# A transformer tower on one core: layer norms scaled on ScalarE, strided loads cut into single steps, and a new timetable

## The chip, the cores and the metric

The kernel runs on one core of one Trainium2 chip. The core has a matrix engine (TensorE, PE in the profile), a vector engine (VectorE, DVE), an activation engine (ScalarE, ACT), a general engine (GpSimd, POOL) and a queue that starts transfers (SyncE, SP). The metric is the device time of one execution in microseconds (us), the median of several.

## The reference, cut to what matters

128 sequences of 128 tokens, 256 features. Token embedding with a layer norm, attention with 16 heads and relative positions, and a gated feed-forward layer:

```python
x = word_emb[ids] + pos + type_emb[types]
h = (x - mean(x)) * rsqrt(var(x) + 1e-12) * gamma + beta
n = layernorm(h)                               # (h - mean) / sqrt(var + 1e-5)
q, k, v = n @ Wq, n @ Wk, n @ Wv               # 16 heads of 16
rel = clip(l - m, -64, 64) + 64
logits = (q k^T + q . Ek[rel] + k . Eq[rel] + Eq[rel] . Ek[rel]) / sqrt(16)
a = softmax(logits)
h = h + a @ v + sum_m a[l, m] Ev[rel[l, m]]
n = layernorm(h); p = n shifted by one token
r = sigmoid((mu_r n + (1 - mu_r) p) @ Wr^T)
k = relu((mu_k n + (1 - mu_k) p) @ Wk^T) ** 2
h = h + r * (k @ Wv^T)
```

## The kernel before

The 128 sequences are worked in 32 groups of four. A group is cut into some sixty named steps (`stats1`, `relq`, `logits`, ...), some of them with an index (16 chunks of `relq` and of `relk`, 16 heads in `logits`). The dictionary `TIMETABLE` gives each step a first time, a distance between its indices and their number. The time of a step of group g is 30 g + first + distance x index; `program` sorts all steps of all groups by that time, and every engine runs its own steps in this order, in a strict queue. So the timetable holds no durations: it is an order, written by hand, with steps of three or four groups interleaved. Semaphores make each step wait for its inputs and for its PSUM bank (`place`, `left`).

One group passes these stages. The words are gathered (`gather`, POOL), position and type are added, the mean and variance are taken on DVE (`stats0`), POOL forms the inverse root in two instructions (`root0`, function `inverse_root`), DVE normalises four rows of 256 (`apply0`, helper `normalise`, L740), POOL scales and offsets (`gamma`, `beta`). The second norm follows the same way: `stats1`, `root1`, `apply1`. PE turns the rows (`turn1`), forms the k and q products, ACT and DVE split them into three bf16 parts (`k_first`, `k_left`, ... ), and SP writes them to DRAM and loads them back as slots (`k_load`, `q_load`, `kc_load`; each one step that issues six transfers in a row).

PE then runs 16 chunks of `relq` (L956) and 16 of `relk` (L968). Each chunk fills a bank that ACT or DVE must empty into the tiles `rq` and `rk`: ACT takes the chunks listed in `RQ_ON_SCALAR` (12 of 16) and `RK_ON_SCALAR` (10 of 16), DVE the others (L795, L802). `logits` (L983 and a transpose of `rk`, L895) begins when all of `rk` is out of PSUM; DVE adds `rq` and takes the row maximum (L815), POOL subtracts it (`centre`, L537), PE turns the result (`probT`, L895), ACT takes the exponential (`exp_out`, L627), PE weighs the values (`weigh` L1007, `turn`, `weigh_rel` L1029). The relative part goes through DRAM (`weigh_rel_out`, `orel_load`) before DVE adds it (`combine`, L838). POOL adds the residual, the third norm follows (`stats2`, `root2`, `apply2`), then `turn2`, the mixing, `gate`, `key`, `value`, and `store`.

`normalise` before computes (row - mean) * root on DVE with two scalars per partition:

```python
vec.tensor_scalar(dst[:, b * D:(b + 1) * D], src[:, b * D:(b + 1) * D],
                  mv[kind][:, 2 * b:2 * b + 1], rstd[kind][:, b:b + 1], ALU.subtract, ALU.mult)
```

Of the kernel before, what the change touches and what calls it, by code (L numbers as in the profile page):

```python
# [36 lines left out]
NPART = 3  # L37
SLOTS = 6
# [10 lines left out]
    fetch=(-50.8, 0, 1),  # L49
    gather=(-51.3, 4.2, 4),  # L50
    position=(-32.4, 0, 1),
    type=(-34.6, 0, 1),
    stats0=(-30.5, 0, 1),
    root0=(-32.4, 0, 1),
    apply0=(-30.0, 0, 1),
    gamma=(-30.8, 0, 1),
    beta=(-30.2, 0, 1),
    stats1=(-28.7, 0, 1),
    root1=(-23.2, 0, 1),
    apply1=(-25.5, 0, 1),  # L60
    turn1=(-23.9, 0.1, 2),
    turn1_out=(-24.0, 0.1, 2),
    k=(-21.8, 2.0, 2),
    k_first=(-22.3, 1.2, 2),
    k_left=(-21.6, 1.8, 2),
    k_second=(-21.5, 2.7, 2),
    k_third=(-20.8, 1.7, 2),
    k_turn=(-19.8, 1.3, 2),
    k_load=(-15.3, 0, 1),
    q_load=(-5.3, 0, 1),  # L70
    kc_load=(-3.3, 0, 1),
    q=(-19.4, 4.6, 2),
    q_first=(-16.5, 3.4, 2),
    q_left=(-15.9, 3.0, 2),
    q_second=(-13.4, 3.6, 2),
    q_third=(-14.3, 1.8, 2),
    relq=(2.5, 0.1, 16),
    relk=(5.0, 0.1, 16),
    v=(4.8, 0.9, 2),
    v_out=(5.6, 0.1, 2),  # L80
    logits=(8.4, 1, 16),
    centre=(9.4, 1, 16),
    probT=(11.9, 1, 16),
    exp_out=(13.3, 1, 16),
    weigh=(17.9, 4, 4),
    weigh_out=(19.4, 4, 4),
    turn=(19.4, 4, 4),
    turn_out=(18.9, 4, 4),
    weigh_rel=(32.3, 0.4, 4),
    weigh_rel_out=(32.1, 0.6, 4),  # L90
    orel_load=(36.0, 0, 1),
    combine=(37.8, 0, 1),
    residual=(38.9, 0, 1),
    stats2=(45.2, 0, 1),
    root2=(46.2, 0, 1),
    apply2=(47.2, 0, 1),
    turn2=(49.8, 0.8, 2),
    turn2_out=(51.5, 0.6, 2),
    mix_r=(49.5, 0, 1),
    scale_k=(53.3, 0, 1),  # L100
    mix_k=(50.9, 0, 1),
    gate=(53.0, 0.4, 2),
    gate_out=(54.6, 2.1, 2),
    key=(54.2, 3.0, 2),
    key_out=(58.3, 1.7, 2),
    square=(59.0, 1.5, 2),
    value=(60.2, 1.4, 2),
    value_out=(60.1, 3.1, 2),
    store=(57.6, 0, 1))
# [11 lines left out]
def tower_kernel(nc, ids, types, word, pos, typ, gamma, beta, wq, wk, wv, eq, ek, ev,  # L121
                 wr_t, wk_t, wv_t, mu_r, mu_k, out):
    ctx = ExitStack()
    with ctx:
        def sb(name, shape, dt=fp32):
            return ctx.enter_context(nc.sbuf_tensor(name, shape, dt))

        def sem(name):
            return ctx.enter_context(nc.semaphore(name))
# [4 lines left out]
        qs = sb("qs", [P, HB * S], bf16)  # L134
# [39 lines left out]
        rstd = [sb(f"rstd{i}", [P, GB]) for i in range(3)]  # L174
        mx = sb("mx", [P, HB])
# [67 lines left out]
        rstd_ready = [sem(f"rstd_ready{i}") for i in range(3)]  # L243
        normed = [sem(f"normed{i}") for i in range(3)]
# [11 lines left out]
        kc_in = sem("kc_in")  # L256
# [79 lines left out]
        def _(sp):  # L336
# [54 lines left out]
            def parts_to_slots(g, dram, slots, k_side, out_done, in_done):  # L391

                row = TOK * H // CT
                for e in range(CT):
                    sp.wait_ge(out_done[e], 16 * (g + 1))
                    for base, n, q0, dq, k0, dk in reversed(BLOCKS):
                        first, step = (k0, dk) if k_side else (q0, dq)
                        sp.dma_start(slots[base * HD:(base + n) * HD, e * row:(e + 1) * row],
                                     bass.AP(dram.tensor, (first * D + e * P) * TOK,
                                             [[row, HD], [step * D * TOK, n], [1, row]])).then_inc(in_done, 16)  # L400
# [10 lines left out]
            def k_load(g):  # L411
                if past(g):
                    through(g - 1, "relq", NRC - 1)
                parts_to_slots(g, k_dram, ks, True, k_out, k_in)

            def k_turn(g, e):
                if e == 0 and past(g):
                    sp.wait_ge(kc_in, 16 * SLOTS * g)
# [53 lines left out]
        def _(pool):  # L472
# [79 lines left out]
        def _(act):  # L552
# [126 lines left out]
            steps = dict(turn1_out=turn1_out, q_first=q_first, q_second=q_second, k_first=k_first, k_second=k_second, k_turn=k_turn,  # L679
# [5 lines left out]
        def _(dve):  # L685
# [183 lines left out]
            def value_out(g, i):  # L869
# [18 lines left out]
        def _(pe):  # L888
# [83 lines left out]
            def logits(g, u):  # L972

                if u == 0:
                    pe.wait_ge(kc_in, 16 * SLOTS * (g + 1))
                    for bank, n in left("relk", g, range(NRC)):
                        pe.wait_ge(empty[bank], n)
                bank, n = place("logits", g, u)
                pe.wait_ge(empty[bank], n)
                for b in range(GB):  # L980
                    n = GB * u + b
                    dst = ps[bank][:, b * S:(b + 1) * S]
                    mm(dst, qs4[0:KR, u, :, b], kc4[0:KR, u, b, :], start=True, stop=False)  # L983
                    ins = transpose(dst, rk3[:, n, :], start=False, stop=True)
                ins.then_inc(full[bank], 1)
# [115 lines left out]
```

## Time and profile before

| what | value |
|---|---|
| median of 3 runs | 2261.17 us (2252.32 to 2262.85) |
| the profiled execution | 2250.37 us, span of its instructions 2248.5 us |
| granted TensorE clock, mean | 0.969 of full speed |
| busy: PE, DVE, ACT, POOL | 2035.6, 1674.7, 1335.1, 1174.0 us |
| instructions traced | 74721 |

The span runs from the first to the last instruction; the 1.9 us around it belong to the execution's own time. Busy shares are averages over the 32 groups; a bound is read from the waits inside one group's period.

### The profile page before, as it was taken

What the parts mean: (1) busy time and instruction counts of PE and PEld (TensorE: products, weight loads), DVE (VectorE), ACT (ScalarE), POOL (GpSimd) and SP (SyncE); (2) the same over time, 40 slices, a digit from 0 to 9 for tenths busy, and PEclk for the clock granted to TensorE, in tenths of its full rate; (3) what the DMA queues carried; (4) which work ended last, traced back from release to release, by engine and by line L of the source; (5) the groups of instructions that cost most, each with busy time, mean ns of one, the idle gap of its engine ahead of it and who ended that gap; (6) DMA issues with size and microseconds to landing.
All of it is one profiled execution on the core that took longest, in us unless ns stands there. A gap on an engine that the chain in (4) does not pass through costs nothing.

```text
span 2248.5 us, 74721 instructions
## 1 busy us (share of the span) xinstructions
PE 2035.6 (91%) x29954; PEld 1656.0 (74%) x29954; DVE 1674.7 (74%) x6555; ACT 1335.1 (59%) x2306; POOL 1174.0 (52%) x1097
## 2 busy tenths in 40 slices
PE   2889999999989999999999999999989999999985
PEld 0777777777777777777777877777777777777773
DVE  5577778777778877787777778877778787778662
ACT  3556555665656666566665656666556665656652
POOL 4555466544465544565554565645465555556330
PEclk9899999999999999999999999999999999999997
DMA  4766676565666565666565766565676566665621
GB/s 135 167 148 144 131 159 151 137 154 131 142 156 146 140 144 141 149 144 153 134 154 131 161 153 148 143 150 145 138 161 151 135 157 142 139 167 137 153 52 48
DMA packets 279810, 318.78 MB, mean 142 GB/s; under 512 B 160378, under 2 KB 252714, under 8 KB 260906
## 3 DMA queue, kind: packets, MB, share of 16 engines
q1 hardware_dynamic: 273322, 297.22, 57.7%
q0 software_dynamic: 6144, 16.79, 2.7%
q8 instruction: 239, 3.92, 0.8%
q14 instruction: 105, 0.86, 0.1%
HBM read 187.99 MB, written 125.85 MB: 140 GB/s over the span
## 4 chain that ended last, share of the span: by engine, by line
PE 68%; DVE 13%; issue 9%; ACT 4%; DMA 3%; POOL 2%; SPq 1%; DVEq 0%; POOLq 0%; ACTq 0%
PE ps L914 15%; PE ps L895 14%; PE ps L907 11%; PE ps L1029 8%; PE ps L956 7%; PE ps L1007 5%; PE ps L968 5%; DVE rq L815 4%; DVE mrows L740 3%; PE ps L983 3%; DVE parts L777 2%; ACT kparts L559 2%; POOL rq L537 1%; DVE ps L772 1%; DMA o_dram<-xrk 1%
## 5 line engine op out<-in xcount | busy, mean ns | idle before, releaser
L537 POOL TENSOR_TENSOR rq<-rq,mx 128x512 f32<-128x512 f32 x512 | 552.3, 1091 | 164.1 <-DVE mx L815 158.4
L815 DVE CUSTOM_DVE_ANT_0 rq<-ps,rq 128x128 f32<-128x128 f32 x2048 | 466.2, 283 | 30.8 <-PE ps L895 27.4
L627 ACT ACTIVATE rk<-ps 128x512 f32<-128x512 f32 x512 | 323.8, 650 | 252.8 <-PE ps L895 250.2
L500 POOL DMA_INDIRECT rows<-in_word,idt x128 | 154.4, 1206 | 515.3 <-DMA tyt<-in_types 286.5
L895 PE MATMUL ps<-ident,rk 128*128 128x128 f32 x2048 | 406.0, 278 | 0.0
L983 PE MATMUL ps<-kc,qs 96*128 96x128 bf16 x2048 | 380.5, 222 | 8.1 <-issue 5.1
L895 PE MATMUL ps<-ident,rq 128*128 128x128 f32 x2048 | 307.5, 275 | 17.0 <-ACT rk L627 11.4
L895 PEld LDWEIGHTS ps<-ident,rk 128*128 128x128 f32 x2048 | 294.0, 144 | 33.3 <-issue 29.4
L983 PEld LDWEIGHTS ps<-kc,qs 96*128 96x128 bf16 x2048 | 231.5, 114 | 70.5 <-issue 67.9
L895 PEld LDWEIGHTS ps<-ident,rq 128*128 128x128 f32 x2048 | 237.1, 141 | 54.9 <-POOL rq L537 34.5
L559 ACT ACTIVATE rq<-ps 128x512 f32<-128x512 f32 x384 | 206.2, 602 | 104.1 <-PE ps L956 103.9
L1029 PE MATMUL ps<-rk,avt 128*16 128x64 f32 x8192 | 198.4, 253 | 54.3 <-issue 54.1
L1029 PEld LDWEIGHTS ps<-rk,avt 128*16 128x16 f32 x8192 | 164.4, 107 | 74.5 <-issue 69.0
L559 ACT ACTIVATE parts<-ps 128x512 bf16<-128x512 f32 x256 | 150.7, 591 | 108.8 <-DVE ps L772 56.2
L956 PE MATMUL ps<-ks,eqw 99*128 99x64 bf16 x4096 | 169.4, 201 | 47.3 <-issue 32.8
L956 PEld LDWEIGHTS ps<-ks,eqw 99*128 99x128 bf16 x4096 | 148.5, 103 | 74.5 <-issue 57.7
L559 ACT ACTIVATE xrk<-ps 128x512 f32<-128x512 f32 x128 | 77.4, 605 | 208.1 <-PE ps L1029 207.6
L795 DVE COPY rq<-ps 128x512 f32<-128x512 f32 x128 | 83.8, 689 | 155.9 <-PE ps L956 155.8
L559 ACT ACTIVATE rk<-ps 128x512 f32<-128x512 f32 x320 | 166.9, 607 | 48.0 <-PE ps L968 48.0
L802 DVE COPY rk<-ps 128x512 f32<-128x512 f32 x192 | 129.7, 690 | 84.6 <-PE ps L968 83.4
L815 DVE DVE_READ_ACCUMULATOR2_ANT mx<- 128x1 f32 x2048 | 165.2, 81 | 0.4
L1007 PE MATMUL ps<-rk,vx 128*17 128x128 f32 x4096 | 144.0, 280 | 21.8 <-DVE ot L825 21.8
(83 smaller groups left out, 3898.4 us busy)
## 6 DMA issues: line engine op xcount, KB each, us to landing
o_dram<-xrk SPq DMA_DIRECT2D x128, 256.0 KB, 4.0
k_dram<-parts SPq DMA_DIRECT2D x64, 384.0 KB, 2.5
kc_dram<-kparts SPq DMA_DIRECT2D x64, 384.0 KB, 2.7
ks<-k_dram SPq DMA_DIRECT2D x64, 384.0 KB
q_dram<-parts SPq DMA_DIRECT2D x64, 384.0 KB, 7.0
qs<-q_dram SPq DMA_DIRECT2D x64, 384.0 KB, 5.3
kc<-kc_dram SPq DMA_DIRECT2D x64, 384.0 KB, 10.0
ks<-k_dram SPq DMA_DIRECT2D x64, 256.0 KB
```

Source lines behind the costliest of these rows:

```text
L500: gps.indirect_dma_start(rows[:, b * D:(b + 1) * D], None, word, bass.IndirectOffsetOnAxis(ap=idt[:, b:b + 1], axis=0)).then_inc(words_in, 16)
L537: gps.tensor_tensor(part, part, mx[:, GB * u:GB * (u + 1)].unsqueeze(2).broadcast_to([P, GB, S]), ALU.subtract).then_inc(centred, 1)
L559: return nc.scalar.activation(dst, src, ACT.Copy)
L627: nc.scalar.activation(pt5[:, u].rearrange("p x b y -> p b x y"), ps[bank][:, :].rearrange("p (b x y) -> p b x y", b=GB, y=2), ACT.Exp, sc ...
L815: ins = vec.tensor_tensor_reduce(out=rq3[:, n, :], in0=ps[bank][:, b * S:(b + 1) * S], in1=rq3[:, n, :], scale=1.0, scalar=LOWEST, op0=ALU ...
L895: return mm(dst, src, ident[:, :], is_transpose=True, **kw)
L907: ins = mm(dst[:, :], w[:, c * D + e * P:c * D + (e + 1) * P], src(c), start=c == 0, stop=c == CT - 1)
L914: ins = mm(dst[:, n * D:(n + 1) * D], src(c, 2 * i + n), w[:, c * D:(c + 1) * D], start=c == 0, stop=c == CT - 1)
L956: ins = mm(ps[bank][:, i * HB:(i + 1) * HB], eqw[0:KR1, S - 1 - m:TW - m], ks4[0:KR1, :, m, :], start=True, stop=True)
L983: mm(dst, qs4[0:KR, u, :, b], kc4[0:KR, u, b, :], start=True, stop=False)
L1007: ins = mm(ps[bank][32 * j:32 * j + VW, b * S:(b + 1) * S], vx4[:, b, hd, :], pt5[:, hd, :, b, :], start=True, stop=True, tile_position=(0 ...
L1029: ins = mm(ps[bank][32 * j:32 * j + HD, i * HB:(i + 1) * HB], avt[:, (S - 1 - l) * HD:(S - l) * HD], pt5[:, :, l // 2, :, l % 2], start=Tr ...
```

## The change

1. `normalise` moves from DVE to ACT: `Identity(root * row + shift)`, with scale and bias read per partition. The steps `apply0`, `apply1`, `apply2` are now ACT's.
2. `inverse_root` on POOL gets two more instructions of 128 x 4, `shift = -(mean * root)`, each waiting for the one before.
3. `k_load`, `q_load`, `kc_load` become six steps each of one transfer; a `q_load` or `kc_load` of the first eight heads waits only for `logits` of head 7 of the group before, and `logits` waits for each half of `kc` apart.
4. ACT empties 8 chunks of `relq` (was 12) and 11 of `relk` (was 10).
5. Every time of the timetable, and the order of the banks, is set anew.

The core of the diff:

```diff
-    root0=(-32.4, 0, 1),
-    apply0=(-30.0, 0, 1),
+    root0=(-32.2, 0, 1),
+    apply0=(-29.3, 0, 1),
...
-    stats1=(-28.7, 0, 1),
-    root1=(-23.2, 0, 1),
-    apply1=(-25.5, 0, 1),
+    stats1=(-28.4, 0, 1),
+    root1=(-24.4, 0, 1),
+    apply1=(-27.6, 0, 1),
...
-    k_load=(-15.3, 0, 1),
-    q_load=(-5.3, 0, 1),
-    kc_load=(-3.3, 0, 1),
+    k_load=(-15.9, 1.5, 6),
+    q_load=(-6.2, 0.5, 6),
+    kc_load=(-3.4, 2.2, 6),
...
-RK_BANK = (1, 5, 4, 0, 3, 2)
-RQ_BANK = (3, 1, 2, 0)
-RK_ON_SCALAR = (0, 2, 3, 5, 6, 9, 11, 13, 14, 15)
-RQ_ON_SCALAR = (0, 1, 2, 3, 4, 5, 6, 7, 10, 11, 12, 14)
+RK_BANK = (5, 4, 2, 3, 1, 0)
+RQ_BANK = (1, 2, 3, 0)
+RK_ON_SCALAR = (1, 2, 3, 5, 7, 9, 11, 12, 13, 14, 15)
+RQ_ON_SCALAR = (0, 1, 5, 7, 9, 11, 13, 14)
...
+            def parts_to_slots(g, i, dram, slots, k_side, out_done, in_done):
...
             def q_load(g, i):
                 if past(g):
-                    through(g - 1, "logits", H - 1)
+                    through(g - 1, "logits", H // CT * (i // len(BLOCKS) + 1) - 1)
...
                 gps.tensor_tensor(rstd[kind][:, :], rstd[kind][:, :], neghalf[:, :], ALU.pow).then_inc(rstd_ready[kind], 1)
+                pool.wait_ge(rstd_ready[kind], g + 1)
+                gps.tensor_tensor(shift[kind][:, :], mv[kind][:, 0::2], rstd[kind][:, :], ALU.mult).then_inc(shifted[kind], 1)
+                pool.wait_ge(shifted[kind], g + 1)
+                gps.tensor_scalar(shift[kind][:, :], shift[kind][:, :], -1.0, None, ALU.mult).then_inc(shift_ready[kind], 1)
...
+            def normalise(kind, g, src, dst):
+                act.wait_ge(shift_ready[kind], g + 1)
+                apart(act)
+                for b in range(GB):
+                    nc.scalar.activation(dst[:, b * D:(b + 1) * D], src[:, b * D:(b + 1) * D], ACT.Identity,
+                                         bias=shift[kind][:, b:b + 1], scale=rstd[kind][:, b:b + 1]).then_inc(normed[kind], 1)
...
-                    pe.wait_ge(kc_in, 16 * SLOTS * (g + 1))
+                if u % (H // CT) == 0:
+                    pe.wait_ge(kc_in[u // (H // CT)], 16 * SLOTS // CT * (g + 1))
```

What the two tables say, sorted, for the part of a period between `turn` of one group's last four heads and `logits` of the next group, and for the end of the period. Steps marked ' belong to a group other than the one whose `relq` and `relk` run.

```
PE before    turn3' value1' weigh_rel0' relq0-2 weigh_rel1' relq3-6 weigh_rel2' relq7-10 weigh_rel3' relq11-15 v0
             relk0-7 v1 relk8-10 turn1_0' relk11 turn1_1' relk12-15 k0' logits0 logits1 k1' logits2 q0' logits3 probT0
PE after     turn3' value1' relq0 weigh_rel0' relq1 weigh_rel1' relq2 weigh_rel2' weigh_rel3' relq3-4 v0 relq5-15
             relk0-15 v1 turn1_0' turn1_1' logits0 k0' k1' logits1 logits2 q0' logits3 logits4 probT0
ACT before   weigh_out3' weigh_rel_out0' relq (3) weigh_rel_out1' ... relk (10), v_out, turn1_out between them
ACT after    weigh_out3' apply0' relq0 weigh_rel_out0' relq1 weigh_rel_out1-3' apply1' relq (6) v_out0 relk (11) v_out1
DVE before   turn_out2' stats0' apply0' value_out0' turn_out3' stats1' value_out1' relq (4) apply1' relk (6) combine'
DVE after    turn_out2' stats0' stats1' turn_out3' value_out0' value_out1' relq (8) relk (5) combine' k_left0' logits0
SP before    store' (waits for value_out1') weigh_rel_out0-3' orel_load' fetch'
SP after     kc_load2 store' (waits for value_out1') fetch' weigh_rel_out0-3' orel_load' kc_load3-5
POOL before  gather0' residual' centre0-3 gather1' ... centre15 position' root0' gamma' beta' root1'
POOL after   gather0-2' residual' gather3' centre0-4 root2' centre5-8 position' centre9-15 root0' gamma' beta' root1'
PE's end     before: probT14 weigh2 probT15 key1' turn2 weigh3 value0' turn3
             after:  key0' probT13 probT14 turn2 probT15 key1' weigh3 value0' turn3
```

## Rows read from the trace of the kernel before

**Rows 1.** The page: busy us (share of the span) of each engine.

```profile
PE 2035.6 (91%) x29954; PEld 1656.0 (74%) x29954; DVE 1674.7 (74%) x6555; ACT 1335.1 (59%) x2306; POOL 1174.0 (52%) x1097
```

**Rows 2.** The page: the chain that ended last, shares of the span by engine.

```profile
PE 68%; DVE 13%; issue 9%; ACT 4%; DMA 3%; POOL 2%; SPq 1%; DVEq 0%; POOLq 0%; ACTq 0%
```

**Rows 3.** One line (L833, once a group): duration min/median/max ns, first and last start.

```profile
L833 DVE RECIPROCAL rden<-ot x32: 543/545/547, 141.6 to 2202.7; 128x64 f32<-128x64 f32 x32
```

**Rows 4.** Two stretches: length, busy of PE PEld DVE ACT POOL, granted clock, DMA.

```profile
1000.31:1026.59 26.28, 23.74 (x553) 20.16 (x552) 17.19 (x34) 15.73 (x31) 7.03 (x7) 0.94 0.54 119
1026.59:1067.60 41.01, 39.50 (x384) 31.47 (x385) 35.08 (x172) 25.64 (x42) 29.42 (x28) 1.00 0.69 165
```

**Rows 5.** The timeline of PE, same period: start us, us, what, [idle before].

```profile
1000.31 0.60 PE L895 MATMUL ps<-ident,pv 128*128 128x128 f32 x4
...
1002.57 1.41 PE L1029 MATMUL ps<-rk,avt 128*16 128x64 f32 x64
...
1008.49 0.26 PE L1029 MATMUL ps<-rk,avt 128*16 128x64 f32 x1 [2.38 <-issue]
1008.69 1.89 PE L956 MATMUL ps<-ks,eqw 99*128 99x64 bf16 x32
...
1012.19 1.13 PE L956 MATMUL ps<-ks,eqw 99*128 99x64 bf16 x32
...
1024.47 1.96 PE L907 MATMUL ps<-normT,w_k 128*128 128x512 f32 x4
1026.59 0.22 PE L983 MATMUL ps<-kc,qs 96*128 96x128 bf16 x1 [0.16 <-issue]
...
1036.10 0.63 PE L895 MATMUL ps<-ident,rq 128*128 128x128 f32 x4 [0.83 <-ACT rk L627]
...
1063.49 0.60 PE L895 MATMUL ps<-ident,pv 128*128 128x128 f32 x4
1064.72 1.12 PE L1007 MATMUL ps<-rk,vx 128*17 128x128 f32 x32 [0.63 <-DVE ot L825]
...
1067.60 0.60 PE L895 MATMUL ps<-ident,pv 128*128 128x128 f32 x4
```

**Rows 6.** The timeline of ACT, same period.

```profile
1009.33 2.06 ACT L559 ACTIVATE rq<-ps 128x512 f32<-128x512 f32 x4
```

**Rows 7.** The timeline of DVE, same period.

```profile
1000.52 2.34 DVE L740 TENSOR_SCALAR rows<-rows,mv,rstd 128x256 f32<-128x256 f32 x4 [1.60 <-POOL rstd L489]
...
1025.56 2.05 DVE L838 TENSOR_TENSOR h<-ot,orel 128x512 f32<-128x512 f32 x2 [0.60 <-DMA orel<-o_dram]
```

**Rows 8.** The timeline of POOL, same period: the roots of two norms.

```profile
1008.86 1.04 POOL L489 TENSOR_TENSOR rstd<-rstd,neghalf 128x4 f32<-128x4 f32 x1
...
1066.73 1.05 POOL L489 TENSOR_TENSOR rstd<-rstd,neghalf 128x4 f32<-128x4 f32 x1
```

**Rows 9.** The timeline of SP, same period.

```profile
1009.78 0.40 SPq L464 DMA_DIRECT2D out<-h  x1
1010.37 7.22 SPq L446 DMA_DIRECT2D o_dram<-xrk  x4
1021.34 1.79 SPq L457 DMA_DIRECT2D orel<-o_dram  x4
```

**Rows 10.** Instructions by line and form: busy us, mean ns | idle before, releasers.

```profile
L740 DVE TENSOR_SCALAR mrows<-h,mv,rstd 128x256 f32<-128x256 f32 x128 | 90.6, 767 | 1.6 <-POOL rstd L489 1.6
...
L740 DVE TENSOR_SCALAR rows<-hid,mv,rstd 128x256 f32<-128x256 f32 x128 | 44.0, 408 | 1.6 <-POOL rstd L489 1.6
L649 ACT ACTIVATE xrk<-ps,mur 128x512 f32<-128x512 f32 x64 | 44.7, 699 | 0.0
...
L559 ACT ACTIVATE mixT<-ps 128x512 f32<-128x512 f32 x64 | 38.0, 594 | 18.3 <-PE ps L895 18.3
...
L487 POOL TENSOR_SCALAR rstd<-mv 128x4 f32<-128x4 f32 x96 | 22.0, 229 | 223.7 <-DVE mv L735 223.7
...
L554 ACT ACT_TABLE_LOAD x1 | 1.3, 1283 | 0.7 <-PEq L1091 0.7
```

More of the change, by code:

```diff
@@ L48 @@
 TIMETABLE = dict(
[L49 to L53, printed above, removed]
-    root0=(-32.4, 0, 1),
-    apply0=(-30.0, 0, 1),
-    gamma=(-30.8, 0, 1),
-    beta=(-30.2, 0, 1),
-    stats1=(-28.7, 0, 1),
-    root1=(-23.2, 0, 1),
-    apply1=(-25.5, 0, 1),
[L61 to L66, printed above, removed]
@@ L67 @@
-    k_third=(-20.8, 1.7, 2),
-    k_turn=(-19.8, 1.3, 2),
-    k_load=(-15.3, 0, 1),
-    q_load=(-5.3, 0, 1),
-    kc_load=(-3.3, 0, 1),
[L72 to L109, printed above, removed]
+    fetch=(-58.3, 0, 1),
+    gather=(-51.3, 0.6, 4),
+    position=(-39.1, 0, 1),
+    type=(-32.9, 0, 1),
+    stats0=(-32.0, 0, 1),
+    root0=(-32.2, 0, 1),
+    apply0=(-29.3, 0, 1),
+    gamma=(-31.1, 0, 1),
+    beta=(-30.2, 0, 1),
+    stats1=(-28.4, 0, 1),
+    root1=(-24.4, 0, 1),
+    apply1=(-27.6, 0, 1),
+    turn1=(-23.0, 0.4, 2),
+    turn1_out=(-21.8, 0.2, 2),
@@ new lines @@
+    k=(-20.8, 0.7, 2),
+    k_first=(-21.6, 2.6, 2),
+    k_left=(-21.3, 0.9, 2),
+    k_second=(-21.5, 3.6, 2),
+    k_third=(-20.8, 1.7, 2),
+    k_turn=(-17.8, 2.4, 2),
+    k_load=(-15.9, 1.5, 6),
+    q_load=(-6.2, 0.5, 6),
+    kc_load=(-3.4, 2.2, 6),
+    q=(-18.6, 4.6, 2),
+    q_first=(-15.4, 1.6, 2),
+    q_left=(-16.0, 3.7, 2),
+    q_second=(-15.0, 4.3, 2),
+    q_third=(-15.4, 5.0, 2),
+    relq=(1.9, 0.15, 16),
+    relk=(4.3, 0.15, 16),
+    v=(2.6, 4.1, 2),
+    v_out=(4.1, 3.6, 2),
@@ new lines @@
+    logits=(9.1, 1, 16),
+    centre=(12.0, 1, 16),
+    probT=(13.1, 1, 16),
+    exp_out=(13.8, 1, 16),
+    weigh=(18.0, 4, 4),
+    weigh_out=(18.4, 4, 4),
+    turn=(19.6, 4, 4),
+    turn_out=(19.6, 4, 4),
+    weigh_rel=(32.0, 0.1, 4),
+    weigh_rel_out=(32.0, 0.1, 4),
+    orel_load=(33.1, 0, 1),
+    combine=(38.6, 0, 1),
+    residual=(40.3, 0, 1),
+    stats2=(43.2, 0, 1),
+    root2=(46.4, 0, 1),
+    apply2=(49.2, 0, 1),
+    turn2=(50.1, 1.6, 2),
+    turn2_out=(51.0, 1.0, 2),
+    mix_r=(51.6, 0, 1),
@@ L110 @@
+    scale_k=(54.7, 0, 1),
+    mix_k=(53.6, 0, 1),
+    gate=(54.5, 0.6, 2),
+    gate_out=(54.7, 1.8, 2),
+    key=(56.0, 3.3, 2),
+    key_out=(56.5, 3.3, 2),
+    square=(58.3, 1.7, 2),
+    value=(60.9, 0.8, 2),
+    value_out=(61.7, 0.3, 2),
+    store=(61.3, 0, 1))
 PRODUCT_BANK = dict(turn1=(6, 0), k=(7, 6), q=(0, 7), v=(6, 7),
                     turn2=(6, 7), gate=(6, 7), key=(6, 7), value=(6, 7))
-RK_BANK = (1, 5, 4, 0, 3, 2)
-RQ_BANK = (3, 1, 2, 0)
-RK_ON_SCALAR = (0, 2, 3, 5, 6, 9, 11, 13, 14, 15)
@@ L174, in tower_kernel @@
         rstd = [sb(f"rstd{i}", [P, GB]) for i in range(3)]
+        shift = [sb(f"shift{i}", [P, GB]) for i in range(3)]
         mx = sb("mx", [P, HB])
@@ L243, in tower_kernel @@
         rstd_ready = [sem(f"rstd_ready{i}") for i in range(3)]
+        shifted = [sem(f"shifted{i}") for i in range(3)]
+        shift_ready = [sem(f"shift_ready{i}") for i in range(3)]
         normed = [sem(f"normed{i}") for i in range(3)]
@@ L255, in tower_kernel @@
         kc_out = [sem(f"kc_out{e}") for e in range(CT)]
-        kc_in = sem("kc_in")
+        kc_in = [sem(f"kc_in{e}") for e in range(CT)]
         centred = sem("centred")
@@ L389, in parts_to_dram @@
                              parts3[:, :, e * TOK:(e + 1) * TOK]).then_inc(out_done[e], 16)
-            def parts_to_slots(g, dram, slots, k_side, out_done, in_done):
+            def parts_to_slots(g, i, dram, slots, k_side, out_done, in_done):
                 row = TOK * H // CT
[L394 to L400, printed above, removed]
+                e, (base, n, q0, dq, k0, dk) = i // len(BLOCKS), BLOCKS[-1 - i % len(BLOCKS)]
+                first, step = (k0, dk) if k_side else (q0, dq)
+                sp.wait_ge(out_done[e], 16 * (g + 1))
+                apart(sp)
+                sp.dma_start(slots[base * HD:(base + n) * HD, e * row:(e + 1) * row],
+                             bass.AP(dram.tensor, (first * D + e * P) * TOK,
+                                     [[row, HD], [step * D * TOK, n], [1, row]])).then_inc(in_done, 16)
             def through(g, name, arg):
@@ L409, in k_third, with k_load @@
                 parts_to_dram(g, e, k_dram, "k", k_out, k_in)
-            def k_load(g):
+            def k_load(g, i):
                 if past(g):
                     through(g - 1, "relq", NRC - 1)
-                parts_to_slots(g, k_dram, ks, True, k_out, k_in)
+                parts_to_slots(g, i, k_dram, ks, True, k_out, k_in)
             def k_turn(g, e):
-                if e == 0 and past(g):
-                    sp.wait_ge(kc_in, 16 * SLOTS * g)
+                if past(g):
+                    sp.wait_ge(kc_in[e], 16 * SLOTS // CT * g)
                     apart(sp)
@@ L426, in q_third, with q_load, kc_load @@
                 parts_to_dram(g, e, q_dram, "q", q_out, q_in)
-            def q_load(g):
+            def q_load(g, i):
                 if past(g):
-                    through(g - 1, "logits", H - 1)
-                parts_to_slots(g, q_dram, qs, False, q_out, q_in)
-            def kc_load(g):
+                    through(g - 1, "logits", H // CT * (i // len(BLOCKS) + 1) - 1)
+                parts_to_slots(g, i, q_dram, qs, False, q_out, q_in)
+            def kc_load(g, i):
                 if past(g):
-                    through(g - 1, "logits", H - 1)
-                parts_to_slots(g, kc_dram, kc, True, kc_out, kc_in)
+                    through(g - 1, "logits", H // CT * (i // len(BLOCKS) + 1) - 1)
+                parts_to_slots(g, i, kc_dram, kc, True, kc_out, kc_in[i // len(BLOCKS)])
             def weigh_rel_out(g, c):
@@ L486, in inverse_root @@
                 apart(pool)
+                if past(g):
+                    pool.wait_ge(normed[kind], GB * g)
+                    apart(pool)
                 gps.tensor_scalar(rstd[kind][:, :], mv[kind][:, 1::2], EPS[kind], None, ALU.add).then_inc(eps_added[kind], 1)
@@ L559, in copy, with apply0, apply1, apply2 @@
                 return nc.scalar.activation(dst, src, ACT.Copy)
+            def normalise(kind, g, src, dst):
[4 more added lines that the diff above has]
+                                         bias=shift[kind][:, b:b + 1], scale=rstd[kind][:, b:b + 1]).then_inc(normed[kind], 1)
+            def apply0(g):
+                normalise(0, g, rows, rows)
+            def apply1(g):
+                normalise(1, g, h[g % 3], rows)
+            def apply2(g):
+                if past(g):
+                    act.wait_ge(result, 2 * g)
+                normalise(2, g, h2, mrows)
             def turned(c):
@@ L677, in square @@
                 nc.scalar.activation(t, t, ACT.Square).then_inc(squared, 1)
-            steps = dict(turn1_out=turn1_out, q_first=q_first, q_second=q_second, k_first=k_first, k_second=k_second, k_turn=k_turn,
+            steps = dict(apply0=apply0, apply1=apply1, apply2=apply2, turn1_out=turn1_out, q_first=q_first, q_second=q_second, k_first=k_first, k_second=k_second, k_turn=k_turn,
                                v_out=v_out, relq=relq, relk=relk, exp_out=exp_out, weigh_out=weigh_out,
@@ L757, in stats0 @@
                 statistics(0, g, rows, x_ready, 1)
-            def apply0(g):
-                normalise(0, g, rows, rows)
             def stats1(g):
                 statistics(1, g, h[g % 3], h_ready, 2)
-            def apply1(g):
-                normalise(1, g, h[g % 3], rows)
             def left_over(g, e, i, use):
@@ L879, in value_out @@
                    .then_inc(result, 1)
-            steps = dict(type=type_, stats0=stats0, apply0=apply0, stats1=stats1, apply1=apply1, q_left=q_left, q_third=q_third,
+            steps = dict(type=type_, stats0=stats0, stats1=stats1, q_left=q_left, q_third=q_third,
                                k_left=k_left, k_third=k_third, relq=relq, relk=relk, logits=logits, turn_out=turn_out,
-                               combine=combine, stats2=stats2, apply2=apply2,
+                               combine=combine, stats2=stats2,
                                mix_r=mix_r, mix_k=mix_k, value_out=value_out)
```

10 lines of the change are left out of this document (2 added, 8 removed).

## The prediction

> **What bounds the kernel now.** I read the page first. PE is busy for 91% of the span, DVE 74%, ACT 59%, POOL 52% [rows 1]; the chain that ended last lies on PE for 68% and on DVE for 13%, and 9% of it is "issue", an engine waiting for nothing that the profile shows [rows 2]. So PE's strict order sets the time, and the question is where PE waits. A line that runs once a group gives the period: (2202.7 - 141.6) / 31 = 66.5 us [rows 3]. I then took one period, 67.3 us, apart into two stretches, T being the start of the last `turn` of a group, at 1000.31 [rows 4, 5].
>
> The first stretch, T to the first `logits`, is 26.28 us. PE is busy for 23.74 of it, ACT for 15.73, and the granted clock is 0.94. The reader is to see one PE stall of 2.38 us there, inside `weigh_rel`, put down to "issue" [rows 5]. This is the part with the smallest matmuls. After the stall, 32 matmuls of `relq` take 1.89 us, and 1.13 us a little later [rows 5]: the clock fell after the stall (to 1.2 of 2.4 GHz in part, as the mean of 0.94 says), so a stall there costs about 1 us more than its own length. The second stretch, `logits` to the next `turn`, is 41.01 us with PE busy for 39.50 at full clock. Its visible waits are 0.83 us for ACT's exponential and 0.63 us for DVE's `turn_out` [rows 5].
>
> **The change part by part.**
>
> *Normalising on ACT.* Removed from DVE: 12 instructions a group. Undisturbed they take 408 ns, but those of `apply2`, which run while POOL runs `centre`, take 767 ns on average [rows 10]. Added on ACT: 12 instructions of 128x256 with two per-partition operands, a form that the trace lacks. The nearest rows are a copy of 128x512 at 594 ns and the same with one such operand at 699 ns [rows 10], so an operand costs 105 ns. Bounds: below, half of 594, 0.30 us; above, as if 256 columns cost what 512 do, 594 + 210 = 0.80 us. I take 0.5, about the middle of the two, since part of the 594 goes with the columns. Four are 2.0 us, between 1.2 and 3.2.
>
> The rows thus say that the move is nearly even: four `apply2` instructions cost DVE 3.1 us, and would cost ACT 2.0. The Trainium skill, ScalarE: Activation LUTs, section Rules for kernel authors, speaks against it: adds and multiplies belong on VectorE. By that rule all 12 instructions lose, and with that page's 186 + 0.833 x 256 + 2 x 93 = 585 ns, an estimate, against 408 ns the loss would be 12 x 0.177 = 2.1 us a group, 66 us if all lay on the path; no run here shows the 585 yet.
>
> *Two more POOL instructions for each root.* Each is 128x4; the nearest row, the add of the same size, takes 229 ns [rows 10]; with its semaphore hop I take 0.3 us, so 0.6 us later release. Below: nothing, where ACT arrives later than the release. Above: 1.04 us each, as the power takes [rows 8].
>
> *The late chain in the first stretch.* `apply0'`, `gamma'`, `beta'`, `stats1'`, `root1'`, `apply1'` hang on each other. Before, `apply0'` ended at 1002.86 (T + 2.55) [rows 7] and `root1'` at 1009.90 (T + 9.6) [rows 8], 7.05 us later. In the new order `turn2` stands before `probT15`, `key1'`, `weigh3`, `value0'` on PE, not just before `weigh3` and `value0'`. From the start of `turn2`, `root0` ended 4.29 us later (1067.78 [rows 8] less 1063.49 [rows 5]); with 0.6 that is 4.9. From `turn2` to T were 4.1 us [rows 5]; with `key1'` (1.96, as `k`) and `probT15` and without the 0.63 wait they are about 5.8. So `apply0'` can start at T - 0.9 and ends at T + 1.1, and `root1'` releases `apply1'` at T + 1.1 + 7.05 + 0.6 = T + 8.8. Queued behind `apply1'` on ACT are six `relq`, eleven `relk` and `v_out0`; PE waits for those.
>
> *The first stretch, new.* `weigh_rel` starts at T + 2.26 [rows 5]. Four parts of 1.41 are 5.6, three `relq` chunks 0.85 (a quarter of 1.13 each), one stall of 2.38 as before: T + 11.1. ACT empties the last part by T + 11.8, three microseconds after `apply1'` was released, so that wait costs nothing; its cover is `weigh_rel`. Then ACT alone: 2.0 for `apply1'` and 18 emptyings at 0.515 (2.06 for four [rows 6]), 9.3: T + 23.1. PE meanwhile has less to do. `relk15` waits for the bank of `relk9`, which ACT empties five before the end (T + 20.5); then come `v1` and `turn1`, 3.1 us, so `logits0` is at T + 23.7. Before it was at T + 26.28, but with `k0` ahead of it, now behind: 1.96 go to the second stretch. Net -2.6 + 2.0 = -0.6 us.
>
> *DVE there.* It now waits in `stats1'` ahead of `turn_out3'` and both `value_out'`, and has three more `relq` and one `relk` less, each about 0.69 at most. `store'` waits for `value_out1'` as before (T + 9.5 [rows 9]); I put it at T + 10.2, and `fetch'` is now between it and the `weigh_rel_out'` transfers, 0.8 us on SP. These were issued over 7.22 us and `orel` began to load at 1021.34 [rows 9], so `combine` could start only at T + 25.25, on its DMA wait [rows 7]. In the new order all four are ready when SP comes: issued by T + 13.5, and with the 3.7 us from the end of the issue to `orel` (1021.34 - 1017.59) and 4.2 to `combine` [rows 7, 9] it starts at about T + 21.5. That is 3.7 us earlier, while `logits0` comes 2.6 earlier.
>
> *The second stretch, new.* `key1'` between `turn2` and `weigh3` covers the 0.63 wait for `turn_out`. Of the 0.83 wait I give back half, 0.4, since `exp_out0` now stands before the second `k_turn` on ACT. POOL issues three gathers before `residual'`, so `centre0` is about as late as PE's `probT0`: +0.2. Sum -0.85.
>
> *The loads.* The same 18 transfers, in other places of SP's queue. Those of `kc` for heads 8 to 15 go behind `orel_load'`, at about T + 19, and are wanted by `logits8`, some 15 us later; nothing. Cover gone, they would stop PE at `logits8`.
>
> **Sum.** -0.6 - 0.85 = -1.45 us a period, times 31 = -45, plus 1 for a longer tail (three more instructions' latency after the last `stats2`). The profiled execution took 2250.37 us, so 2206; the median of the runs stands 10.8 above that execution, so 2217, or -2%.
>
> **The rivals.** About 0.5%, 11 us, can be told from no change.
>
> (A) The forecast, 2190 to 2249: 0.42.
>
> (B) PE's stall goes too. `v0` now breaks the run of small matmuls earlier, and later PE waits for ACT anyway. For it: the stall needs a dense stretch. Against it: four `weigh_rel` parts now stand closer. Without 2.38 a period: 2217 - 74 = 2143. Chance 0.14, below 2190.
>
> (C) No change. ACT's instruction costs 0.8: `apply1'` takes 3.2, +1.2 a period, 2254. For it: ACT is the line that sets the first stretch. Against it: half the columns. The Trainium skill's rule above points this way. Chance 0.16.
>
> (D) Slower. Place: ACT's queue at `apply1'`. If `root1'` releases later than T + 11.8, all of `relq` waits with it, microsecond for microsecond; from T + 13.25 the gain is gone. For it: five engines' steps hang on `apply0'`, which stands behind `weigh_out3'`, and DVE blocks in `stats1'`. Against it: a margin of 3 us. At T + 15 the line ends 3.2 later: 2217 + 99 = 2316. Two stalls instead of one add 74 as well, 2291. Chance 0.25, above 2272.
>
> (E) `Identity` makes ACT switch tables. The trace has one load of 1.283 us for all its functions [rows 10], and `Identity` is not among them. In and out at `apply0'` and `apply1'`: 5.1 us, 2217 + 159 = 2376. Chance 0.03. The same page, section Table sets: the hidden batching unit, puts identity in every set, which would make it nothing.
>
> The predicted time is A's, 2217. Below 2130 lies about half of B, above 2312 about 0.1 of D and E: the range is 2130 to 2312, and A's own is 2190 to 2249. Faster 0.56, same 0.16, slower 0.28.
>
> **What would show it.** The new ACT instruction near 0.5 us; `logits0` 23 to 24 us after `turn3'`; ACT without idle time from `apply1'` to `relk15`; `combine` no longer waiting for its DMA when `relk` ends; no wait for `turn_out` before `weigh3`; one table load. Wrong it is if ACT waits at `apply1'` for `root1'`, if PE's "issue" stalls double, or if `probT0` waits long for `centre0`.

## The result and the profile after

The changed kernel took 2165.61 us (2160.86 to 2168.45, 6 runs) beside 2259.57 for the kernel before: ratio 0.9609, 95% interval 0.9572 to 0.9647. It is faster, by 94 us where 42 were forecast. Run again later ("changed, again" in the table below) it took 2164.43 us and the kernel before 2237.65, 73 us apart: the kernel before moves by some 20 us from one set of runs to the next, the changed one by 1. The span of the profiled executions fell from 2248.5 to 2162.7 us.

The page gives the engines' busy times; DVE lost 174 us of work, ACT gained 134, PE lost 17 [rows 1].

```profile
PE 2018.9 (93%) x29954; PEld 1641.9 (76%) x29954; DVE 1500.5 (69%) x6267; ACT 1469.2 (68%) x2594; POOL 1168.4 (54%) x1289
```

The same period as before in PE's timeline. T is 1020.34 here.

```profile
1020.34 0.60 PE L910 MATMUL ps<-ident,pv 128*128 128x128 f32 x4
...
1022.84 1.42 PE L1045 MATMUL ps<-rk,avt 128*16 128x64 f32 x64
...
1026.21 2.64 PE L1045 MATMUL ps<-rk,avt 128*16 128x64 f32 x128
...
1031.08 3.26 PE L971 MATMUL ps<-ks,eqw 99*128 99x64 bf16 x88
1034.18 4.59 PE L983 MATMUL ps<-qs,ekw 96*128 96x64 bf16 x128
...
1041.30 0.22 PE L999 MATMUL ps<-kc,qs 96*128 96x128 bf16 x1
...
1083.86 0.60 PE L910 MATMUL ps<-ident,pv 128*128 128x128 f32 x4
```

Nothing interrupts `weigh_rel` (L1045): the 2.38 us of "issue" [rows 5] are not there, although its last two parts now stand directly behind each other. `logits` starts at T + 21.0; the forecast was T + 23.7. The table of waits says how general that is. Its columns are who waited for what, us in total, times, longest. First the kernel before:

```profile
PE ps L1029 <- issue: 54.1, 34, 3.3
PE ps L956 <- issue: 32.8, 23, 3.6
...
PE ps L1007 <- DVE ot L825: 21.8, 32, 2.4
...
PE ps L895 <- ACT rk L627: 11.4, 31, 0.8
```

and the changed kernel:

```profile
PE ps L910 <- POOL rq L547: 15.0, 30, 1.8
PE ps L999 <- DVE mx L833: 14.1, 21, 1.2
PE ps L929 <- ACT xrk L706: 10.8, 32, 1.3
...
PE ps L1045 <- issue: 9.0, 10, 3.8
...
PE ps L971 <- issue: 3.0, 4, 1.0
```

The issue waits of `weigh_rel` and `relq` fell from 86.9 to 12.0 us, by 75 us while the span fell by 86. That the one made the other is for the experiments to show. The granted clock rose from 0.969 to 0.988.

What differs around that place is the traffic. The windows give, for six microseconds each, PE's busy time and, in the last three columns, the granted clock, the DMA share and GB/s. Before, T being 1000.3:

```profile
994.30:1000.30 6.00, 5.38 (x52) 3.69 (x50) 3.26 (x12) 3.89 (x7) 1.10 (x2) 1.00 1.04 199
1000.30:1006.30 6.00, 5.81 (x164) 4.93 (x163) 4.86 (x8) 2.06 (x4) 4.84 (x5) 1.00 0.86 160
1006.30:1012.30 6.00, 3.81 (x101) 3.38 (x101) 2.88 (x10) 2.60 (x5) 2.20 (x3) 0.72 0.27 88
```

and after, T being 1020.3:

```profile
1014.30:1020.30 6.00, 5.69 (x53) 3.74 (x52) 2.08 (x9) 4.62 (x10) 1.71 (x4) 1.00 0.36 64
1020.30:1026.30 6.00, 6.00 (x171) 5.22 (x173) 1.39 (x4) 3.09 (x7) 5.09 (x4) 1.00 0.01 3
1026.30:1032.30 6.00, 6.00 (x188) 5.47 (x189) 5.68 (x14) 4.31 (x9) 1.71 (x4) 1.00 0.27 90
```

Before, the transfer engines were full until some 5 us after T. After, they stand idle there. SyncE's own timeline shows why. Before, q was issued from T - 12.4 and all of kc from T - 8.4:

```profile
987.92 3.86 SPq L398 DMA_DIRECT2D qs<-q_dram  x6
991.89 3.60 SPq L398 DMA_DIRECT2D kc<-kc_dram  x6
```

After, q is issued from T - 17.9, half of kc from T - 11.9, and the other half only at T + 20.3:

```profile
1002.47 5.79 SPq L401 DMA_DIRECT2D qs<-q_dram  x6
1008.45 1.89 SPq L401 DMA_DIRECT2D kc<-kc_dram  x3
1029.81 0.40 SPq L467 DMA_DIRECT2D out<-h  x1
...
1031.93 3.68 SPq L449 DMA_DIRECT2D o_dram<-xrk  x4
1038.74 1.72 SPq L460 DMA_DIRECT2D orel<-o_dram  x4
1040.64 1.90 SPq L401 DMA_DIRECT2D kc<-kc_dram  x3
```

Instructions come by such transfers too. The page of the kernel before has two queues of them (packets, MB, share of the engines):

```profile
q8 instruction: 239, 3.92, 0.8%
q14 instruction: 105, 0.86, 0.1%
```

PE has 59908 of the 74721 instructions, about the share that q8 has of the bytes, so I read q8 as PE's. In the packet records of the trace before, PE has 56 issue waits over 0.25 us; each of the 56 ends 1.2 to 2.0 us after the end of the last q8 packet, and ahead of each of the 15 over 2.2 us the other queues had kept the 16 engines full (share 0.99 or more in each microsecond) from 6 to 1 us before it. Three of them (wait's start, us; start of the last q8 packet against it; resumption after that packet's end; share of the engines in the six microseconds before the wait and the two after its start):

```
869.15 2.22  q8 -0.42  resumes +1.27   1.02 1.02 1.01 1.02 1.02 0.70 | 0.10 0.00
1006.11 2.38  q8 -0.35  resumes +1.40   1.02 1.02 1.02 1.03 1.02 0.67 | 0.01 0.00
1676.59 3.61  q8 +0.75  resumes +1.47   1.00 1.02 1.02 1.02 1.03 0.98 | 0.60 0.04
```

In these three the packet starts as the data drain; in others of the 15 it starts while the engines are still full. The changed kernel shows the other side: of its 16 such waits, ten came after six microseconds without any data. They lasted 0.26 to 0.96 us, and each ended 1.2 to 1.5 us after a packet's end. So in these steps PE is close to outrunning its packets even with idle engines, and traffic makes it worse.

Hence the **load theory**: PE's stalls are its instruction packets held up behind data, and the places of the loads decide. Its rivals: the **norm theory** (the gain is DVE's relief), and the **order theory** (the new order of PE's dense steps keeps it from stalling, as the prediction's rival B had it).

### The profile page after: what moved, and what is told of

Same layout as the page of the kernel before. It is cut to its first block and busy times, and to the rows that moved or that the text cites. A ratio compares the mean times of both kernels' runs of the same rounds, so it can differ in the third digit from the quotient of the medians.

```text
span 2162.7 us, 76204 instructions
## 1 busy us (share of the span) xinstructions
PE 2018.9 (93%) x29954; PEld 1641.9 (76%) x29954; DVE 1500.5 (69%) x6267; ACT 1469.2 (68%) x2594; POOL 1168.4 (54%) x1289
## 5 line engine op out<-in xcount | busy, mean ns | idle before, releaser
L547 POOL TENSOR_TENSOR rq<-rq,mx 128x512 f32<-128x512 f32 x512 | 531.6, 1063 | 120.8 <-DVE mx L833 120.0
L833 DVE CUSTOM_DVE_ANT_0 rq<-ps,rq 128x128 f32<-128x128 f32 x2048 | 455.7, 284 | 19.6 <-PE ps L910 18.2
L510 POOL DMA_INDIRECT rows<-in_word,idt x128 | 146.8, 1147 | 444.1 <-PE ps L910 367.8
L760 DVE BATCH_NORM_STATS2 bn<-hid 128x6 f32<-128x256 f32 x128 | 48.2, 420 | 255.5 <-POOL hid L539 255.5
L1045 PE MATMUL ps<-rk,avt 128*16 128x64 f32 x8192 | 178.9, 244 | 9.2 <-issue 9.0
L813 DVE COPY rq<-ps 128x512 f32<-128x512 f32 x256 | 161.9, 684 | 35.5 <-PE ps L971 31.0
L569 ACT ACTIVATE rq<-ps 128x512 f32<-128x512 f32 x256 | 145.3, 597 | 58.2 <-PE ps L971 56.4
L1045 PEld LDWEIGHTS ps<-rk,avt 128*16 128x16 f32 x8192 | 155.8, 102 | 17.7 <-issue 12.4
L856 DVE TENSOR_TENSOR h<-ot,orel 128x512 f32<-128x512 f32 x64 | 64.9, 1055 | 149.9 <-DMA orel<-o_dram 149.9
L833 DVE DVE_READ_ACCUMULATOR2_ANT mx<- 128x1 f32 x2048 | 167.2, 82 | 0.0
L493 POOL TENSOR_SCALAR rstd<-mv 128x4 f32<-128x4 f32 x96 | 21.7, 226 | 246.4 <-DVE mv L766 243.7
```

The costliest lines, as they stand in the source:

```text
L510: gps.indirect_dma_start(rows[:, b * D:(b + 1) * D], None, word, bass.IndirectOffsetOnAxis(ap=idt[:, b:b + 1], axis=0)).then_inc(words_in, 16)
L547: gps.tensor_tensor(part, part, mx[:, GB * u:GB * (u + 1)].unsqueeze(2).broadcast_to([P, GB, S]), ALU.subtract).then_inc(centred, 1)
L813: vec.tensor_copy(rq3[:, :, RC * c:RC * (c + 1)], ps[bank][:, :].rearrange("p (m n) -> p n m", n=HB)).then_inc(empty[bank], 1)
L833: ins = vec.tensor_tensor_reduce(out=rq3[:, n, :], in0=ps[bank][:, b * S:(b + 1) * S], in1=rq3[:, n, :], scale=1.0, scalar=LOWEST, op0=ALU ...
L856: vec.tensor_tensor(h2[:, TOK * i:TOK * (i + 1)].rearrange("p (b h d) -> p b h d", b=2, d=HD), ot4[:, pair, :, 0:HD], orel4[:, pair, :, :] ...
L1045: ins = mm(ps[bank][32 * j:32 * j + HD, i * HB:(i + 1) * HB], avt[:, (S - 1 - l) * HD:(S - l) * HD], pt5[:, :, l // 2, :, l % 2], start=Tr ...
```

## The experiments

All ratios are to the kernel before, run on the same chip beside each. For the table, the starts of the last `turn` and of the first `logits` matmul of each group were taken from the timeline and averaged over 24 middle groups (over 24 others near them, the period of the kernel before comes out between 66.96 and 67.58). "Issue" is the sum of PE's issue waits on `weigh_rel` and `relq`.

| run | ratio (interval) | period us | T to `logits` | rest | issue us |
|---|---|---|---|---|---|
| before | 1 | 67.29 | 26.66 | 40.63 | 86.9 |
| changed | 0.9609 (0.9572, 0.9647) | 64.56 | 21.33 | 43.23 | 12.0 |
| loads in blocks again | 0.9847 (0.9803, 0.9890) | 66.34 | 23.20 | 43.14 | 56.6 |
| before, loads spread | 1.0246 (1.0199, 1.0293) | 69.38 | 22.69 | 46.69 | 6.0 |
| before, loads spread and fetch early | 0.9843 (0.9792, 0.9894) | 65.86 | 22.60 | 43.26 | 4.8 |
| changed, norms on DVE | 1.0127 (1.0084, 1.0170) | 68.44 | 21.37 | 47.06 | 11.0 |
| changed, norms on DVE, earlier | 0.9695 (0.9653, 0.9738) | 65.03 | 22.16 | 42.87 | 11.2 |
| before, norms on ACT | 1.1217 (1.1144, 1.1289) | 76.24 | 24.34 | 51.90 | 31.2 |
| changed, 6 extra transfers early | 0.9673 (0.9629, 0.9717) | 64.59 | 21.30 | 43.29 | 9.2 |
| changed, 6 extra late | 0.9669 (0.9627, 0.9712) | 64.54 | 21.29 | 43.25 | 10.0 |
| changed, again | 0.9658 (0.9607, 0.9709) | 64.58 | 21.39 | 43.20 | 11.6 |
| changed, 12 extra early | 0.9759 (0.9706, 0.9811) | 65.40 | 22.15 | 43.24 | 33.8 |
| changed, `apply2` on DVE | 0.9639 (0.9600, 0.9679) | 64.49 | 21.41 | 43.09 | 7.5 |
| the same, two chunks to DVE | 0.9654 (0.9615, 0.9693) | 64.61 | 21.40 | 43.21 | 12.0 |

In the kernel before and the three runs with its order, T to `logits` has the first k product in it, about 2 us; with the new order the rest has it.

**Loads in blocks again.**

```diff
-    k_load=(-15.9, 1.5, 6),
-    q_load=(-6.2, 0.5, 6),
-    kc_load=(-3.4, 2.2, 6),
+    k_load=(-15.3, 0, 6),
+    q_load=(-5.3, 0, 6),
+    kc_load=(-3.3, 0, 6),
...
-                    through(g - 1, "logits", H // CT * (i // len(BLOCKS) + 1) - 1)
+                    through(g - 1, "logits", H - 1)
```

> The changed kernel with its k, q and kc loads put back as blocks of six in the places they had before, all of q and kc waiting for the last head's logits. Load theory (PE's issue stalls in weigh_rel and relq are its instruction transfers held up behind data transfers, so the places of the loads decide): the 12 us of issue waits on those two lines go back to 60 to 90 us and the time rises by 40 to 90 us, to 2205 to 2255. Norm theory (the gain is DVE's relief): within 10 us of the changed kernel, issue waits near 12 us. Order theory (the gain is the new order of PE's dense steps): the same, no rise.

The wait table's rows are the load theory's:

```profile
PE ps L1045 <- issue: 48.4, 43, 4.6
...
PE ps L971 <- issue: 8.2, 7, 1.8
```

The issue waits came back to 56.6 us, just under the expected 60, and the span rose by 53 us to 2215.5, all of it in the first stretch. Norms and order were the new ones, so neither rival explains the rise. That 30 us fewer came back than the kernel before had fits the places as well: averaged over the 24 groups, q was issued 14.0 us before T here and 12.4 there, and the engines' share fell under 0.6 in the fourth microsecond after T here and in the sixth there.

**Before, with the loads spread.**

```diff
-    q_load=(-5.3, 0, 1),
-    kc_load=(-3.3, 0, 1),
+    q_load=(-6.2, 0.5, 6),
+    kc_load=(-3.2, 0.2, 3),
+    kc_late=(6.2, 0.1, 3),
```

> The kernel before with the loads alone changed: q in single steps a little earlier, its first half waiting for head 7 only, the first half of kc before the store, the second half behind orel_load. Load theory: issue waits of weigh_rel and relq fall from 87 us to under 40, time 2175 to 2220. Norm and order theories: issue waits stay at 70 to 90, time within 12 us of 2260.

A miss in time and a hit in the waits: issue fell to 6 us with PE's old order and DVE's norms, so neither the new order nor ACT's norms are needed for the stalls to go. But the run was slower than before, by a new wait:

```profile
PE ps L896 <- POOL rq L538: 128.9, 31, 6.6
...
PE ps L1031 <- issue: 4.1, 10, 1.1
...
PE ps L957 <- issue: 1.9, 7, 0.5
```

POOL's `centre` was late because POOL takes `gather`, `residual` and `centre` in a strict order, and the gather waited for ids that `fetch` loads: on SyncE that fetch now stood behind the late half of kc. So the fetch was moved too:

```diff
-    fetch=(-50.8, 0, 1),
+    fetch=(-58.3, 0, 1),
```

> The run before with the loads spread, and the fetch of the ids moved as well, ahead of the partial outputs on SyncE's queue as in the changed kernel; everything else is the old order, with the norms on DVE. In the run with the loads alone the issue waits had gone, but PE waited 129 us for POOL's centring, since the gather stood behind a late fetch. Load theory: issue waits stay under 15 us, the wait for the centring falls under 40 us, ratio to the kernel before 0.955 to 0.985. Norm theory (no gain without the norms on ACT): ratio 0.995 or more.

```profile
PE ps L896 <- ACT rk L628: 32.5, 27, 1.4
PE ps L896 <- POOL rq L538: 25.5, 27, 1.6
...
PE ps L985 <- DVE mx L816: 17.9, 18, 1.9
...
PE ps L1031 <- issue: 3.9, 8, 1.2
```

As expected, if at the upper end: 0.9843, 37 us, with the loads and the fetch alone. The first stretch gained 4.06 us a period and the rest gave 2.63 back: PE now reaches `logits` earlier than ACT, POOL and DVE can follow.

**The norms back on DVE.** First at the new timetable's places, then with `apply2` and `apply1` moved in DVE's queue:

```diff
-    apply1=(-27.6, 0, 1),
+    apply1=(-25.8, 0, 1),
...
-    apply2=(49.2, 0, 1),
+    apply2=(47.0, 0, 1),
```

> The changed kernel with the twelve normalising instructions back on DVE and the two extra POOL instructions gone, at the new timetable's places. Load theory: issue waits stay under 25 us, time within 30 us of the changed kernel (2165 to 2195). Norm theory: most of the 94 us is lost, 2225 to 2270.

> The changed kernel with the norms on DVE, and there apply2 set before its old neighbours (47.0) and apply1 behind the last relq, as in the old order. Place theory (the loss of 114 us with the norms on DVE came from where the timetable, made for ACT, put apply2 in DVE's queue): PE's wait for apply2 falls from 99 to under 35 us, ratio 0.96 to 0.985. Norm theory: DVE has no room for them, ratio 0.995 or more.

The first run looked like a win for the norm theory: nearly all lost, and more. Its longest wait, of the first row, is `turn2` waiting for `apply2`:

```profile
PE ps L898 <- DVE mrows L743: 98.6, 32, 18.2
```

With two numbers of the timetable changed that wait fell to one of 18.7 us at the start, and the ratio to 0.9695. So the loss was the place in the queue, not the engine. ACT's norms would be worth 65.03 - 64.56 = 0.47 us a period, 15 us; but the profiled execution with the norms on DVE was the slowest of its four (2176.65), and the medians differ by 6 to 7 us (2171.56 and 2164.43 to 2165.61).

**Before, with the norms on ACT.** The edit is the diff's `normalise` and `inverse_root` on the old timetable.

> The kernel before with only the norms moved to ACT (with the two extra POOL instructions), old timetable. Load theory: issue waits stay at 70 to 90 us, time 2240 to 2300. Norm theory: 2165 to 2215.

Both theories missed: 12% slower. ACT stood at the head of its queue waiting for POOL, and all that it should have emptied waited behind. ACT's waits:

```profile
ACT rows L576 <- POOL shift L499: 175.1, 33, 12.3
ACT mrows L576 <- POOL shift L499: 90.5, 32, 16.8
```

PE in turn waited 177.8 us for ACT's squares and 98.5 for its exponentials. This is rival D's mechanism, a step that heads ACT's queue and waits for POOL, but in other places: `apply0` (167.7 us) and `apply2` (90.5), and hardly `apply1` (7.5), where D had it. The timetable had to be set anew for the move to be harmless. The issue waits fell as well, to 31.2 us, which the load theory had not expected of old loads. The packet records fit it all the same: T came so late that q had been issued 20.2 us before it on average, and the engines' share was under 0.1 in the two microseconds before T. What the 31.2 us that are left wait for was not looked into.

**Extra traffic.** Copies of 256 KB from DRAM to DRAM, for which nothing waits, issued behind the first half of kc or among the k transfers:

```diff
+    extra=(31.1, 0, 1))
...
+                for i in range(6):
+                    sp.dma_start(spare[256 * i:256 * (i + 1), :], word[256 * i:256 * (i + 1), :]).then_inc(extra_in, 16)
```

> The changed kernel with six extra transfers of 256 KB from DRAM to DRAM a group, for which nobody waits, issued right after the first half of kc, some 10 us before weigh_rel. Load theory: they occupy the transfer engines when PE's dense steps begin, the issue waits rise from 12 us to 40 to 90 us, ratio 0.975 to 1.0. Order theory (the new order of the dense steps is what keeps PE from stalling): issue waits under 20, ratio 0.955 to 0.967.

> The same six extra transfers issued in the logits stretch, among the k transfers. Load theory: that stretch has few instructions per us, so issue waits stay under 25 us, ratio 0.955 to 0.975. If instead extra traffic costs wherever it stands: the ratio equals that of the early place.

The late six did what was expected, the early six did not: no more waits. They had landed about when T came, so the dense steps still met idle engines, and the pair tells nothing apart. Twelve were needed (`range(12)`), beside the changed kernel again, which came out at 0.9658, just outside its expectation:

> The changed kernel itself, to stand beside the next three: ratio 0.957 to 0.965, issue waits of weigh_rel and relq near 12 us.

> The changed kernel with twelve extra transfers of 256 KB a group, issued some 10 us before weigh_rel; with six they had landed before the dense steps began. Twelve reach some 6 to 8 us into weigh_rel. Load theory: issue waits rise to 40 to 90 us, and the ratio to 0.975 to 1.0, with the second stretch unchanged. Order theory: issue waits under 20 us and the ratio of the changed kernel.

The window of six microseconds about T (1037.3) of one group, in which PE does not stop, and the waits of the whole run:

```profile
1037.00:1043.00 6.00, 6.00 (x163) 5.21 (x162) 1.12 (x4) 3.08 (x6) 5.09 (x4) 1.00 0.75 277
```

```profile
PE ps L1056 <- issue: 28.4, 35, 4.9
...
PE ps L982 <- issue: 5.4, 6, 1.1
```

The share there is 0.75 instead of 0.01, the issue waits nearly tripled from 11.6 to 33.8 us (fewer than the 40 expected), and the median rose by 24 us (all four runs at 2181.95 or more, beside 2165.69 or less), with the second stretch unchanged. Traffic alone, which no step waits for, stalls PE in this place. That is the direct test of the load theory. It has an open end: the engines were full until 4 us after T on average, at least as long as with the loads in blocks, and the waits were fewer (33.8 beside 56.6), so a full share is not the whole measure.

**A better version?** `apply2` alone back on DVE, and then two `relk` chunks taken from ACT:

```diff
-RK_ON_SCALAR = (1, 2, 3, 5, 7, 9, 11, 12, 13, 14, 15)
+RK_ON_SCALAR = (1, 2, 3, 5, 7, 9, 11, 13, 15)
```

> The changed kernel with apply2 alone back on DVE (at 47.0) and without its two POOL instructions; apply0 and apply1 stay on ACT. The rest of the period was 42.87 us with the norms on DVE and 43.2 with them on ACT, the first stretch 22.2 and 21.3. If the two add up: period 64.2, 10 us faster than the changed kernel, ratio 0.953 to 0.959. Norm theory: apply2 on DVE collides with POOL's centring and costs 10 to 30 us more than the changed kernel.

> The same with two relk chunks moved from ACT to DVE (ACT 9, DVE 7), since ACT worked without a gap from apply1 to relk15 in the changed kernel and DVE then waited 4 us for a transfer. If ACT's line sets the first stretch, as the prediction had it: first stretch 0.5 to 1.0 us shorter, 15 to 30 us less than the run with apply2 on DVE, ratio 0.94 to 0.95. If PE itself sets it by now: no change against that run.

`apply2` on DVE gave 2159.79 us beside 2164.43, 5 us where 10 were expected and too little to build on. The second edit left the first stretch at 21.40 us. ACT's line, which the prediction took for the bound, no longer sets that stretch, and shortening it gains nothing.

## Why the prediction was wrong in size

**What held.** Four normalising instructions on ACT took 2.07 us (2.0 forecast); the two POOL instructions took 0.6 from the end of the power to the release. `apply0'` ran from T - 1.0 to T + 1.0 (forecast T - 0.9 to T + 1.1). POOL released `apply1'` at T + 8.65 (T + 8.8), and ACT then worked 11.35 us without a gap (11.3):

```profile
1019.30 2.07 ACT L576 ACTIVATE rows<-rows,shift,rstd 128x256 f32<-128x256 f32 x4 [0.35 <-POOL shift L499]
...
1029.41 2.07 ACT L576 ACTIVATE rows<-hid,shift,rstd 128x256 f32<-128x256 f32 x4
1031.52 3.35 ACT L569 ACTIVATE rq<-ps 128x512 f32<-128x512 f32 x6
1034.76 0.60 ACT L569 ACTIVATE vx<-ps 128x512 f32<-128x512 f32 x1
1035.24 5.52 ACT L569 ACTIVATE rk<-ps 128x512 f32<-128x512 f32 x11
```

The wait for `turn_out` is gone, as forecast. There is still one table load, so rival E is out. One such ACT instruction took 588 or 589 ns; the Trainium skill, ScalarE: Activation LUTs, section What ACT_TABLE_LOAD costs, leads to 585, and the trace agrees.

**The step that failed** is "one stall of 2.38 as before", and with it the sentence on the loads that ends in "nothing". I asked of each transfer when its data were wanted. I did not ask what else used the engines while it ran. The stalls of that kind, which I had in front of me as "issue", fell by 75 us over the span, and 44.6 us of them came back when the loads alone went back. Without the stall ACT began `apply1'` at T + 9.1, not T + 11.8, and `logits0` came at T + 21.0, not T + 23.7, the same 2.7 us. In the period shown PE then has no wait between T and `logits0`: its own work sets the stretch, and not ACT's line as the sum had it. Rival B had the effect (2143 us, chance 0.14) with a wrong cause, the order of the dense steps.

**The second stretch** was mis-sized the other way. Beside the k product it was to get 0.85 us shorter; it got 0.64 longer (43.23 - 40.63 - 1.96). This error of 1.5 us a period hides more than half of the 2.7 by which the first stretch was off (5.33 us shorter, 2.6 forecast), so that the sum came as near as it did is luck. The 0.83 us wait for the exponential was that one period's; its mean is 11.4 / 32 = 0.36. And three waits took the place of the old two: for POOL's `centre`, DVE's maximum and ACT's square, 39.9 us in the wait table, 1.25 a period, where I had 0.2. `combine` still waited for its transfer (149.9 us in 30 waits), which the forecast said it would not.

**Of the rule on VectorE** (the Trainium skill, ScalarE: Activation LUTs, Rules for kernel authors): on DVE `apply2` took 611 ns on average beside POOL's centring, in the run with the norms on DVE earlier, and 588 on ACT. The move neither lost the 66 us that the prediction estimated by it nor gained more than 15. The 66 set 408 ns against 585 for all twelve; I had left out the row of `apply0` in the trace before:

```profile
L740 DVE TENSOR_SCALAR rows<-rows,mv,rstd 128x256 f32<-128x256 f32 x128 | 74.0, 641 | 51.2 <-POOL rstd L489 51.2
```

With 641, 408 and 767 ns the mean on DVE was 605, beside 589 on ACT, so the move was even from the start. These means mix two cases: of the 128 `apply2` instructions before, the 95 that met no POOL instruction took 402 ns, and the 33 that met one took 1.82 us. (A slip without weight in the sum: DVE got four more `relq`, not three.)

The gain in parts, by the medians of one set of runs on one chip (the kernel before 2242.62, the six late copies, which cost nothing, for the changed one, 2164.88): loads and fetch 37 us, the rest of the timetable, banks and chunks with the norms on DVE 34, ACT 7. By the periods of the table they are 1.43 us (1.78 when the loads are taken out of the changed kernel), 0.83 and 0.47. So the loads are about half of the gain by either count; what in the rest of the timetable makes the other part was not taken apart. Which of the two moves of the loads (q earlier, half of kc later) does more was not tried.

## What to carry to other kernels

An "issue" wait on a densely issued stretch of PE is a wait like any other: look at the DMA share just ahead of it and at the instruction packets, and try moving bulk loads away from that stretch. When a change in a hand-made order fails, look which step heads the queue that waits; two numbers of a timetable were worth 4%. And when one stretch gets shorter, expect the next one to give part of it back, as the old order did with 2.63 of 4.06 us.

## What the runs showed of the hardware

Transfers of data hold up the packets that bring PE's instructions. With the engines full at T, PE waited for its program in single waits of up to 3.6 us in the kernel before, 86.9 us in all on two steps of small matmuls; with them idle, 12.0 us. Twelve copies a group that nobody waits for brought 22 us of it back. Such a wait shows in no semaphore: the profile calls it "issue", and in the kernel before all 56 longer than 0.25 us ended 1.2 to 2.0 us after the end of an instruction packet.

The waits cost little beyond their own length: putting 44.6 us of them back (50 waits for 14) cost 53 us of span. PE's busy time rose by 13.5 us with them (2032.4 against 2018.9), some 0.4 us for each added wait, as the granted clock fell from 0.988 to 0.981. On average that is less than the microsecond that the prediction read from the one of 2.38 us.
